# Order of the first loads, the first norm and the skip terms in a fused convolution and expert kernel

### What does this kernel compute?

```python
def _L0_xattn_ref(k, v, q, ssm_kernel, D, head_dim):      # k = v = ctx, q = layernorm(x)
    ...
    kv = jnp.einsum('bhil,bhjl->bijhl', k_, v_)           # B, 8, 8, 16 heads, L = 256
    kv_f = jnp.fft.rfft(kv, n=fft_size)
    kernel_f = jnp.fft.rfft(ssm_kernel, n=fft_size)
    y = jnp.fft.irfft(kv_f * kernel_f, n=fft_size)[..., :L]
    out = y + kv * D[None, None, None, :, None]
    out = jnp.einsum('bijhl,bhil->bjhl', out, q_)
    ...

x = x + jnp.tanh(g_xattn[0]) * _L0_xattn_ref(ctx, ctx, _layernorm(x), ssm_kernel, D, 8)
x = x + jnp.tanh(g_ffn[0]) * _L0_ffn_ref(_layernorm(x), Wg, W1, W3, W2, sw1, sw3, sw2)
```

### What was edited?

The tokens `x` of the first group are loaded first by SyncE's queue, and the skip factors second, with a semaphore of their own. The context of the first group goes by ScalarE's queue, so it is no longer between SyncE's loads. VectorE takes the statistics ahead of its chunk of key products, and GpSimd takes the power ahead of its three chunks. VectorE adds the skip terms of four units (eight heads) before slot 0 and those of the other four units in slots 0 to 3, after the products of the slot. ScalarE's tanh and its copy of the router's weights go behind the first tokens, and the low part of those weights moves from before slot 0 to slot 4.

```diff
-            sp.dma_start(ct[:, 0, 0:4 * CW], ctxt[0, :, 0:4 * CW]).then_inc(ctx_first, 16)
+            load_x(0)
+            sp.dma_start(d_bc[:, :], bass.AP(skip_d.tensor, skip_d.offset, [[0, P], [1, H]])).then_inc(skip_in, 16)
             load_toeplitz(0)
-            load_x(0)
-            sp.dma_start(d_bc[:, :], bass.AP(skip_d.tensor, skip_d.offset, [[0, P], [1, H]])).then_inc(small_in, 16)
-            sp.dma_start(ct[:, 0, 4 * CW:], ctxt[0, :, 4 * CW:]).then_inc(ctx_in[0], 16)
...
@@ GpSimd
             pool.wait_ge(dve_consts, 5)
+            scale_and_bias(0)
             kv_place_free(pool, 0, 1)
-            kv_products(pool, 0, 1, 1, kv_pool)
-            scale_and_bias(0)
-            for c in range(2, 4):
+            for c in range(1, 4):
                 kv_products(pool, 0, c, 1, kv_pool)
...
@@ ScalarE
-            act.wait_ge(small_in, 16 * 4)
-            act.activation(tg[:, :], gates[:, :], ACT.Tanh).then_inc(tanh_done, 1)
-            act.activation(wgh[:, :, :], wg_sb[:, :, :], ACT.Copy).then_inc(wg_high, 1)
+            act.dma_start(ct[:, 0, 0:4 * CW], ctxt[0, :, 0:4 * CW]).then_inc(ctx_first, 16)
+            act.dma_start(ct[:, 0, 4 * CW:], ctxt[0, :, 4 * CW:]).then_inc(ctx_in[0], 16)
             norm1(0)
             for c in range(1, 4):
                 squares(0, c)
             q_copy(0)
+            act.wait_ge(small_in, 16 * 3)
+            act.activation(wgh[:, :, :], wg_sb[:, :, :], ACT.Copy).then_inc(wg_high, 1)
+            act.activation(tg[:, :], gates[:, :], ACT.Tanh).then_inc(tanh_done, 1)
...
@@ VectorE
-            def add_skip(k):
-
-                dve.wait_ge(toep_in[k], 16)
-                for h in range(4 * k, 4 * k + 4):
+            def add_skip(u):
+
+                if u % 2 == 0:
+                    dve.wait_ge(toep_in[u // 2], 16)
+                for h in range(2 * u, 2 * u + 2):
                     dve.scalar_tensor_tensor(out=toep[:, h, 0:P], in0=anti[:, :], scalar=d_bc[:, h:h + 1],
                                              in1=toep[:, h, 0:P], op0=ALU.mult, op1=ALU.add).then_inc(diag_added, 1)
 
+            dve.wait_ge(x_in[0], 16)
+            norm_stats(0)
             dve.wait_ge(ctx_first, 16)
             kv_products(dve, 0, 0, 0, kv_dve)
-            dve.wait_ge(x_in[0], 16)
-            norm_stats(0)
-            dve.wait_ge(small_in, 16 * 4)
+            dve.wait_ge(skip_in, 16)
             dve.wait_ge(pool_consts, 2)
-            for k in range(4):
-                add_skip(k)
-            dve.wait_ge(wg_high, 1)
-            dve.tensor_tensor(wgl[:, :, :], wg_sb[:, :, :], plain(wgh[:, :, :]), ALU.subtract).then_inc(wg_low, 1)
+            for u in range(SKIPS_AHEAD):
+                add_skip(u)
             for s in range(SLOTS):
                 if s < CONV:
                     products(s)
+                if s + SKIPS_AHEAD < UNITS:
+                    add_skip(s + SKIPS_AHEAD)
+                if s == UNITS - SKIPS_AHEAD:
+                    dve.wait_ge(wg_high, 1)
+                    dve.tensor_tensor(wgl[:, :, :], wg_sb[:, :, :], plain(wgh[:, :, :]),
+                                      ALU.subtract).then_inc(wg_low, 1)
```

More of the change, by code:

```diff
@@ L70 @@
 LAG = 1
+SKIPS_AHEAD = 4
 PRODS = 2
@@ L231, in build @@
         toep_in = [sem(f"toep_in{k}") for k in range(4)]
+        skip_in = sem("skip_in")
         small_in = sem("small_in")
```

### Where does the old version spend its time?

How to read it: one execution, slowest core, us unless ns; L and a number is a source line. 1 busy time by engine, 2 the same in 40 slices (tenths; PEclk the granted TensorE clock), 3 DMA queues, 4 the chain that set the end, 5 groups by cost and what they waited for, 6 DMA issues and landing times. The chain is left out here.

```text
span 261.9 us, 3970 instructions
## 1 busy us (share of the span) xinstructions
PE 213.5 (82%) x1360; PEld 194.2 (74%) x1360; DVE 156.2 (60%) x461; ACT 78.1 (30%) x146; POOL 143.8 (55%) x146
## 2 busy tenths in 40 slices
PE   0093987962999999999999969994798699999950
PEld 0061766841989989999899959993697699989940
DVE  5799577774389967867665352543255546665320
ACT  1080430481124254301343044330223333434100
POOL 1493999979718897353820640052004765756632
PEclk9998699999579999999997997799689999999995
DMA  7999603004500202021020467059004578843211
GB/s 163 342 377 370 240 0 123 0 1 140 192 1 1 83 0 83 0 99 66 0 80 3 144 205 225 0 161 292 25 4 137 161 233 252 264 124 97 77 54 40
DMA packets 23428, 31.82 MB, mean 121 GB/s; under 512 B 2750, under 2 KB 20902, under 8 KB 23408
## 3 DMA queue, kind: packets, MB, share of 16 engines
q1 hardware_dynamic: 21104, 25.52, 30.6%
q0 software_dynamic: 2304, 6.05, 7.0%
HBM read 21.30 MB, written 10.52 MB: 121 GB/s over the span
## 5 line engine op out<-in xcount | busy, mean ns | idle before, releaser
L368 DVE TENSOR_TENSOR prod<-z,qr 128x512 f32<-128x512 f32 (+4 forms) x160 | 47.3, 362 | 18.6 <-POOL half L510 15.3
L940 PE MATMUL z<-kv,toep 128*128 128x144 f32 x128 | 29.8, 318 | 22.8 <-DVE toep L872 12.8
L940 PEld LDWEIGHTS z<-kv,toep 128*128 128x128 f32 x128 | 24.6, 211 | 31.5 <-issue 26.1
L510 POOL TENSOR_TENSOR half<-prod 128x512 f32<-128x512 f32 x32 | 41.1, 1300 | 10.3 <-DVE prod L368 10.2
L943 PE MATMUL z<-kv,toep 128*128 128x288 f32 x128 | 46.1, 445 | 0.0
L549 POOL DMA_INDIRECT xd_scratch<-xrow,dest x16 | 17.4, 1088 | 32.7 <-DVE xrow L785 29.0
L564 POOL DMA_INDIRECT kv<-base_scratch,tok x16 | 19.6, 1222 | 25.5 <-issue 25.5
L1031 PE MATMUL fb<-xTh,wh_gu 128*128 128x256 f32 x100 | 32.8, 328 | 0.0
L349 POOL TENSOR_TENSOR kv<-ct 128x768 f32<-128x768 f32 x15 | 27.4, 1827 | 7.9 <-DMA ct<-ctxt 7.9
L1031 PE MATMUL z<-xTh,wh_gu 128*128 128x256 f32 x92 | 28.5, 310 | 1.5 <-issue 1.5
L1031 PE MATMUL fb<-xTh,wl_gu 128*128 128x256 f32 x100 | 29.3, 293 | 0.0
(11 more groups left out here) (103 smaller groups left out, 429.7 us busy)
## 6 DMA issues: line engine op xcount, KB each, us to landing
w_gu<-w SPq DMA_DIRECT2D x8, 352.0 KB
half<-w SPq DMA_DIRECT2D x8, 352.0 KB, 4.5
ct<-ctxt SPq DMA_DIRECT2D x3, 768.0 KB, 8.4
xd_scratch<-xrow SPq DMA_DIRECT2D x4, 516.0 KB, 9.7
kv<-xd_scratch SPq DMA_DIRECT2D x8, 258.0 KB
toep<-kpad SPq DMA_DIRECT2D x4, 512.0 KB, 7.5
x_sb<-x SPq DMA_DIRECT2D x4, 512.0 KB, 9.2
out<-x_sb SPq DMA_DIRECT2D x8, 256.0 KB
```

The costliest lines, as they stand in the source:

```text
L368: return eng.tensor_tensor(view(prod, p0 + o, [[512, 2], *od]), view(src, zc + zo, [[stride, 2], *zd]), view(qr, q0 + qo, [[CW, 2], *qd]), ...
L510: pool.tensor_tensor(view(half, (g % 2) * H * 256 + 2 * u * 64, [[H * 64, TERMS], [64, 2], [1, 64]]), first, second, ALU.add).then_inc(hal ...
L940: pe.matmul(view(z[s % 2], k * 512 + GB, [[PL, NPL], [1, GB]]), toep[:, h, P:2 * P], view(kv, o, [[PL, NPL], [1, GB]]), start=True, stop=F ...
```

### What were the times without the change?

| what | value |
|---|---|
| time, median of 3 (lowest, highest) | 262.47 us (261.28, 263.16) |
| the profiled execution: its time, its span | 263.71 us, 261.9 us |
| busy: TensorE, weight load | 213.5 us, 194.2 us |
| busy: VectorE, GpSimd, ScalarE | 156.2, 143.8, 78.1 us |
| mean granted TensorE clock | 0.924 of full speed |
| L368 VectorE products into `prod`, 160 instructions | 47.3 us busy, 18.6 us idle before them |
| L510 GpSimd sums into `half`, 32 instructions | 41.1 us busy, 1300 ns each |
| L349 GpSimd key products, 15 large instructions | 27.4 us busy, 1827 ns each |

### What was expected?

The prediction took GpSimd to set the pace of the slots. GpSimd getting back 4.3 us, against 0.8 us charged for the eight additions in slots 0 to 3, gave -3.5 us: 259.0 us, range 255.8 to 262.3 us.

### Faster or slower?

Run time went down by 1.0%.

The changed kernel takes 259.47 us (median of 11 runs, 256.86 to 261.98) against 262.47 us for the kernel before (11 runs, 260.95 to 264.15). The ratio is 0.9897, 95% interval 0.9852 to 0.9941: about 1% faster. In two later rounds beside other runs of before it was 0.9865 (0.9800 to 0.9929) and 0.9841 (0.9727 to 0.9956). The profiled execution was the slowest of the 11, 261.98 us with a span of 260.2 us, and counts as a slow run (over 1.5% above the fastest), so what its trace alone shows is not the usual case; two further traces of the same kernel stand in the experiments.

A forecast was written before the change was run, and what follows sets the result against it.

The forecast's parts named there:

- Six microseconds off the first products: On VectorE at the start: the first products were expected near 15 us instead of 21.60 us, 6 us earlier.
- The additions, not the norm, end the wait: Before slot 0: the 16 skip additions fill VectorE until 21.59 us, while the turned tokens were ready at 19.04 us.
- GpSimd gets back 4.3 us: On GpSimd before the slots: mostly its 3.97 us of idle time returns, somewhat more if its context lands earlier; 4.3 us.
- The late additions cost 0.8 us: In slots 0 to 3: the eight moved additions are charged 0.8 us, as VectorE has 2.8 us spare in 10.
- They seem to wait out a large product: VectorE's skip additions, 0.36 us in the median, take up to 1.90 us, as long as one large GpSimd key product.
- What is gained arrives at the end: From 90 to 110 us TensorE is busy throughout, with nothing there to soak up an earlier start.

### Why was the prediction right, and where its sizes were off?

The prediction was 259.0 us with a range of 255.8 to 262.3 us; measured were 259.47 us in the first set, and 259.33 and 258.43 us later. **The main cause of the gain is that GpSimd's first sum (of the halves of the first slot's products) starts earlier: at 21.53 to 23.26 us in three traces of the changed kernel, against 26.40 us in the kernel before.** GpSimd sets the pace of the first slots, and it had stood idle for 3.97 us waiting for the second group's statistics, which are VectorE's and come behind the first products. Left with the new loads and norm alone, all 16 skip additions still ahead, the kernel started that sum only 0.77 us earlier and took 260.73 us against 262.24 us (ratio 0.9948, 0.9890 to 1.0006). With the additions alone spread it started 2.08 us earlier and no more, because VectorE then waited 3.14 us for the turned tokens, and took 261.39 us against 262.24 us (0.9985, 0.9948 to 1.0022). Both parts together start it 3.1 to 4.9 us earlier: each takes away the wait that stops the other. That neither part alone is the whole gain is shown by the times only for the additions; for the loads and the norm it rests on the trace, as their interval overlaps with that of the changed kernel beside them (0.9865, 0.9800 to 0.9929).

- *Six microseconds off the first products.* The forecast was about 15 us. Measured were 16.14, 15.80 and 15.87 us against 21.60 us, a gain of 5.5 to 5.8 us.
- *The additions, not the norm, end the wait.* True of the kernel before, but only by 2.6 us: with half of the additions moved and nothing else, the products gained 2.9 us and then the norm held them. The prediction did count a norm earlier by perhaps 3 us; the turned tokens came at 19.04 us and now at 16.04 us, 3.0 us. Not all of it is the earlier load, as the prediction had it. The statistics start 2.6 us earlier, and a small VectorE operation behind them, which had taken 1.64 us beside a large GpSimd key product, now takes 0.17 us; later steps of the norm lose part of this again.
- *GpSimd gets back 4.3 us.* In one trace it was 3.14 us, in two others 4.87 and 4.73 us. The term fell between two cases that the prediction did not know of, so its closeness is luck. What decides is whether the two skip additions of slot 0, the first slot, start ahead of GpSimd's next large key product (0.64 us for the two, in both traces) or 0.04 us behind it (2.39 us); the statistics stand behind them. Nor was it mostly idle time in every trace: in the first, GpSimd still waited 2.23 us, so only 1.74 us of the 3.97 us came back. The other 1.4 us came from its key products, done at 19.77 us instead of 21.18 us. They did not start earlier (10.21 us, before 9.99 us); the first power, which had stood between them, now falls into the wait ahead of them.
- *The late additions cost 0.8 us.* From the first sum to that of slot 5 they cost 0.67, 0.99 and 1.98 us, with mean granted clocks of 1.00, 0.89 and 0.68 from 20 to 36 us. Up to that sum the term is about right at full clock and too small in the traces with a stretch at 1.2 GHz; that the clock is the reason is not shown. With these additions left out (the skip term of eight heads missing) the sums lost nothing, and the kernel took 257.67 us against 259.33 us for the changed one beside it, 1.7 us by the medians. For the whole kernel the term was therefore too small by about half, roughly, as the intervals overlap.
- *They seem to wait out a large product.* Borne out: the longest addition took 1.93 us, a large key product 1.80 to 1.88 us. VectorE's products, which read one operand from PSUM, took 1.48 us for a slot while such a product ran, as at other times. By the Trainium skill, page "SBUF — State Buffer", section "SBUF: two separate sides", VectorE and GpSimd share one pair of ports. Whichever starts first holds it for its whole instruction, and VectorE needs it, beside a GpSimd operation that reads SBUF, where it has two SBUF inputs. By that rule the trace agrees: the addition has two such inputs and took up to 1.93 us, the product from PSUM has one and kept its 1.48 us.
- *What is gained arrives at the end.* Borne out up to the last sum of the convolution: it starts 1.4, 4.1 and 3.8 us earlier in the three traces than the 134.74 us of before. Behind it all kernels run the same program, and still needed 124.3 to 127.2 us to the end of the span, with a mean granted clock of 0.92 to 0.95 from 140 to 254 us; the two do not go together closely (the trace of before has 127.2 us at 0.94, the one with the additions alone 124.3 us at 0.95), so what makes this difference stays open. That spread is about as large as the gain: the traces of the two kernels with one part alone have spans of 258.5 and 257.8 us, no longer than the 257.2 to 260.2 us of the changed kernel. So the end's time must be taken from the medians of several runs, 2.9 to 4.7 us below before's, and not from two spans.

That the measured 259.47 us lies so near to 259.0 us is in part luck: the medians of the three sets were 3.0, 2.9 and 4.7 us below those of before, and what the forecast had put at 4.3 us and 0.8 us varies by more than 1 us from trace to trace.

The granted clock fell to 0.50 between 20 and 36 us in six of eight traces, each time during or behind a wait of TensorE for products. In the first trace of the changed kernel it fell at 22.7 us, in a wait of 3.99 us. With six matmuls put into that wait it fell at 28.5 us, behind a later wait of 2.34 us. In the two traces without a fall there were waits of 2.28 and 2.50 us as well. By the Trainium skill, page "TensorE: Matmul & The Clock Gate", section "What's actually happening", TensorE's clock passes at half rate after little activity and at full rate after enough of it, in a rhythm that does not start with the kernel. By that rule unaltered kernels may differ, and three traces of one kernel agree with it: their mean clocks from 20 to 36 us are 0.68, 1.00 and 0.89. Their longest waits in that time differed too (3.99, 2.28 and 2.67 us), so they do not show the rhythm by itself.

### What carries over to other kernels?

Where an engine's queue holds work of several consumers, look for what stands behind the work in question: here the gain came from the second group's statistics, two steps behind the additions, since the pacing engine waited for them. A start-up path with two limits close to each other (2.6 us here) pays in full only when both are moved; measure each alone before giving either the credit. Small VectorE operations with two SBUF inputs beside long GpSimd operations should be put where GpSimd waits or ahead of its long operation: two that started 0.04 us behind one of 1.81 us took 2.39 us, instead of 0.64 us ahead of it.

### What was unexpected in the hardware?

- A difference of about 0.3 us in the start decides over 1.7 us: slot 0's two additions took 0.64 us when they started at 17.20 or 17.27 us, and 2.39 us when they started at 17.54 us, 0.04 us behind GpSimd's product. The same program showed both.
- Sixteen additions took longer when they started earlier: 11.35 us from 9.48 us on, against 9.79 us from 11.80 us on, as they ran beside four of GpSimd's large key products instead of three.
- A stretch at half clock was free in one schedule, and perhaps not in the next. At a mean of 0.79 from 20 to 36 us the kernel before and the one with only the loads and the norm changed took the same time from the first sum to that of slot 5, to 0.01 us; with additions in the slots the two traces at a mean of 0.89 lost 0.3 us more than the two at full clock.
